# A routed-expert layer on one core: gate and up in one run, the search overlapped otherwise, the first index list for two experts

## The diff under test

Gate and up of an expert are computed in one run over all six hidden tiles, where it was two runs of three tiles with other work between them; a step is now gate and up, the next expert's transposes, and the down product of the expert before. ScalarE and VectorE handle both halves one after the other. The five index lists hold 2, 4, 4, 4 and 2 experts (they were four of 4); the last one is made in step 6. Shared units go chunk by chunk. The base product uses four PSUM banks in place of two, and its first one is done in round nine of the search, behind the transposes of the scores, which stood ahead of round one. The tie count adds tokens above the threshold with one matmul over a VectorE sum (`gts`), where it took eleven. Scores of the first chunk are computed one pair of tiles sooner, and a small activation loads the Sigmoid table ahead. The last expert's down product is not split in two any more, and signals its rows ahead of its rest. Three comparisons (`choice`) stand ahead of the expert loop, where four stood.

```diff
@@ -86,10 +86,13 @@
 F_LEN = 6 * TP
-GX = 4
 GC = 32
+LISTS = [(0, 2), (2, 6), (6, 10), (10, 14), (14, 16)]
 CHUNKS = [(0, 395), (395, 395), (790, N - 790)]
 UNITS = 9
+BASE_BANK = [4, 5, 1, 3]
+SCORE_BANK = [1, 3, 5]
 UNITS_BEFORE = [min(i + 1, UNITS) for i in range(ROUNDS + 1)]
 NCOL = 5
@@ -459,6 +469,12 @@
                 if q + 2 < NPAIR:
                     spectrum(q + 2)
+            for q in range(UNITS):
+                f, (c0, n) = q % 3, CHUNKS[q // 3]
+                pool.wait_ge(s["shu_done"], q + 1)
+                g_.tensor_tensor(hsT[:, f, c0:c0 + n], sg[:, q % 2, 0:n], ug[:, q % 2, 0:n],
+                                 ALU.mult).then_inc(s["shh_done"], 1)
             pool.wait_ge(s["st_out"], 1)
             own(g_.tensor_copy(Rv[:, :, :, 2], stok[:, :, :]))
             own.settle()
@@ -589,35 +599,39 @@
...
                 if q:
                     evac_x3(q - 1)
+                if q == 3:
+                    a_(warm[:, :], cst[:, C_SIG:C_SIG + 1], ACT.Sigmoid)
             evac_x3(NPAIR - 1)
             for c in range(3):
                 scored(c)
...
@@ -632,40 +646,39 @@
             act.wait_ge(s["shh_done"], UNITS)
             evac_lists(1)
-            act.wait_ge(s["shd_ps"], NT)
             gathered(0, 0)
             silu(0, 0)
+            silu(0, 1)
             gathered(1, 1)
-            silu(0, 1)
-            def copy_rest(e, k):
-                act.wait_ge(s["o_done"], e + 1)
+            def copy_rest(e, k, last=0):
+                act.wait_ge(s["o_done"], e + 1 + last)
                 for i in range(4):
                     ins = a_(rest[:, k, i * QD:(i + 1) * QD], rest_ps[i * QG:i * QG + RC, :], ACT.Copy)
                 ins.then_inc(s["rest_done"], 1)
             def step(e, k, last=False, group=None):
                 silu(e, 0)
+                silu(e, 1)
+                if not last:
+                    gathered(e + 1, 1 - k)
                 if group is not None:
                     evac_lists(group)
                 copy_rest(e - 1, 1 - k)
-                if not last:
-                    gathered(e + 1, 1 - k)
-                silu(e, 1)
             step(1, 1)
             step(2, 0)
             step(3, 1, group=2)
             step(4, 0)
             step(5, 1, group=3)
-            step(6, 0)
+            step(6, 0, group=4)
             with act.Fori(3, E // 2 - 1) as i:
                 step(i * 2 + 1, 1)
                 step(i * 2 + 2, 0)
             step(E - 1, 1, last=True)
-            copy_rest(E - 1, 1)
+            copy_rest(E - 1, 1, last=1)
         @block.vector
         def _(dve):
...
@@ -851,16 +864,19 @@
             Tb = bank[7][0:NP, TB0:TB0 + E].unsqueeze(1).to_broadcast([NP, NT, E])
             v.tensor_tensor(eqb[:, :, :], stok[:, :, :], Tb, ALU.is_equal).then_inc(s["eq_done"], 1)
             v.tensor_tensor(gtb[:, :, :], stok[:, :, :], Tb, ALU.is_gt).then_inc(s["eq_done"], 1)
+            dve.wait_ge(s["eq_done"], 2)
+            with nc.allow_low_precision(reason="counts of at most 11"):
+                v.tensor_reduce(gts[:, :], gtb[:, :, :].rearrange("p t e -> p e t"), mybir.AxisListType.X,
+                                ALU.add).then_inc(s["eq_done"], 1)
             base_add(0)
             dve.wait_ge(s["a_ps"], 1)
             flat = lambda x: x[:, :, :].rearrange("p t e -> p (t e)")
-            v.scalar_tensor_tensor(flat(selb), bank[1][0:NP, 0:NT * E], float(CAP), flat(eqb), ALU.is_le,
+            v.scalar_tensor_tensor(flat(selb), bank[0][0:NP, 0:NT * E], float(CAP), flat(eqb), ALU.is_le,
                                    ALU.mult).then_inc(s["seq_done"], 1)
             dve.wait_ge(s["seq_done"], 1)
             v.tensor_tensor(flat(selb), flat(selb), flat(gtb), ALU.add).then_inc(s["sel_done"], 1)
-            base_add(1)
             dve.wait_ge(s["c_ps"], 1)
-            v.tensor_tensor(flat(postok), bank[5][0:NP, 0:NT * E], flat(selb), ALU.mult).then_inc(s["pos_done"], 1)
+            v.tensor_tensor(flat(postok), bank[2][0:NP, 0:NT * E], flat(selb), ALU.mult).then_inc(s["pos_done"], 1)
             dve.wait_ge(s["pos_done"], 1)
             def choice(j):
@@ -888,20 +905,16 @@
                 dve.wait_ge(s["idx_done"], g + 1)
             choice(0)
+            for t in range(1, 5):
+                base_add(t)
+            read_idx(0)
             choice(1)
-            base_add(2)
-            base_add(3)
-            base_add(4)
-            base_add(5)
-            read_idx(0)
+            for t in range(5, 8):
+                base_add(t)
             choice(2)
-            base_add(6)
-            choice(3)
-            base_add(7)
-            base_add(8)
-            base_add(9)
+            for t in range(8, NT):
+                base_add(t)
             read_idx(1)
-            base_add(10)
             def hidden(e, k, hf):
                 dve.wait_ge(s["silu_done"], e * 2 + hf + 1)
@@ -918,6 +931,7 @@
             def step(e, k, pair=None, scat=None, group=None):
                 hidden(e, k, 0)
+                hidden(e, k, 1)
                 if pair is not None:
                     choice(pair)
                 if scat is not None:
@@ -925,17 +939,16 @@
                 outputs(e - 1, 1 - k)
                 if group is not None:
                     read_idx(group)
-                hidden(e, k, 1)
             hidden(0, 0, 0)
-            choice(4)
             hidden(0, 0, 1)
-            step(1, 1, 5)
-            step(2, 0, 6)
-            step(3, 1, 7, scat=32, group=2)
-            step(4, 0, scat=64)
+            choice(3)
+            step(1, 1, 4)
+            step(2, 0, 5)
+            step(3, 1, 6, scat=32, group=2)
+            step(4, 0, 7, scat=64)
             step(5, 1, scat=96, group=3)
-            step(6, 0, scat=128)
+            step(6, 0, scat=128, group=4)
             with dve.Fori(3, E // 2 - 1) as i:
                 step(i * 2 + 1, 1, scat=i * 64 - 32)
                 step(i * 2 + 2, 0, scat=i * 64)
@@ -1040,26 +1053,27 @@
                 c0, n = CHUNKS[c]
                 pe.wait_ge(s["x3T_out"], -(-(-(-(c0 + n) // NP)) // 2))
-                o = bank[c][:, 0:n]
+                o = bank[SCORE_BANK[c]][:, 0:n]
                 t_.matmul(o, g0, x3T[:, 0, c0:c0 + n], start=True, stop=False)
                 t_.matmul(o, g1, x3T[:, 1, c0:c0 + n], start=False, stop=True).then_inc(s["sc_ps"], 1)
-            channels(NPAIR - 2)
             pe.wait_ge(s["pool_const"], 2)
             scores(0)
+            channels(NPAIR - 2)
             channels(NPAIR - 1)
             scores(1)
             scores(2)
-            pe.wait_ge(s["sc_out"], 3)
-            for t in range(NT):
-                n = columns(t)
-                mm = t_.transpose(bank[7][0:n, t * E:(t + 1) * E], S[0:E, t * NP:t * NP + n], ident[0:E, 0:E])
-            mm.then_inc(s["st_ps"], 1)
+            def score_rows():
+                for t in range(NT):
+                    n = columns(t)
+                    mm = t_.transpose(bank[7][0:n, t * E:(t + 1) * E], S[0:E, t * NP:t * NP + n], ident[0:E, 0:E])
+                mm.then_inc(s["st_ps"], 1)
             def unit(q):
-                f, (c0, n) = q // 3, CHUNKS[q % 3]
+                f, (c0, n) = q % 3, CHUNKS[q // 3]
                 if q >= 2:
                     pe.wait_ge(s["shu_done"], q - 1)
                 G, U, c = bank[q % 2][:, 0:n], bank[2 + q % 2][:, 0:n], slice(c0, c0 + n)
@@ -1069,6 +1083,17 @@
                 t_.matmul(G, wsh[D2:P, k:k + P], x3T[D2:P, 1, c], start=False, stop=True)
                 t_.matmul(U, wsh[0:D2, k:k + P], x3T[0:D2, 0, c], start=False, stop=True).then_inc(s["shg_ps"], 1)
+            def base_product(t):
+                n = columns(t)
+                ps = bank[BASE_BANK[t % 4]]
+                pe.wait_ge(s["shh_done"], [(t * NP + n) <= c + w for c, w in CHUNKS].index(True) * 3 + 3)
+                if t >= 4:
+                    pe.wait_ge(s["base_done"], t - 3)
+                for f in range(FST):
+                    mm = t_.matmul(ps[0:n, 0:D], hsT[:, f, t * NP:t * NP + n], wsh[:, SD + f * D:SD + (f + 1) * D],
+                                   start=(f == 0), stop=(f == FST - 1))
+                mm.then_inc(s["shd_ps"], 1)
             pe.wait_ge(ld_sh, 16)
             unit(0)
             for i in range(ROUNDS):
@@ -1076,6 +1101,9 @@
                 t_.matmul(Jb, bo[:, :], cond[:, :], start=True, stop=True).then_inc(s["J_s"], 1)
                 for j in range(UNITS_BEFORE[i], UNITS_BEFORE[i + 1]):
                     unit(j)
+                if i == ROUNDS - 2:
+                    score_rows()
+                    base_product(0)
             pe.wait_ge(s["st_out"], 1)
             pe.wait_ge(s["T_s"], ROUNDS)
@@ -1094,13 +1122,14 @@
             def index_rows(g):
-                pe.wait_ge(s["oh_done"], (g + 1) * GX // 2)
+                a, b = LISTS[g]
+                pe.wait_ge(s["oh_done"], b // 2)
                 if g:
                     pe.wait_ge(s["idx_done"], g)
```

(134 more changed lines are left out.)

## The computation

```python
# b*l = 32*37 = 1184 tokens, d = 192, E = 16 experts, hidden 768, shared hidden 384
h = patch_embedding(x)                       # layer norm, matmul, layer norm, class token, positions
h = h + state_space(layernorm(h))            # long convolution, done by Fourier transforms
x = layernorm(h).reshape(n, d)
scores = sigmoid(x @ gate_weight.T)
capacity = ceil(n / E * TOP_K)               # 148
topk_score, topk_ids = top_k(scores.T, capacity)
xg = x[topk_ids]
gate = silu(einsum('ecd,efd->ecf', xg, Wg))
up = einsum('ecd,efd->ecf', xg, Wu)
out = einsum('ecf,edf->ecd', gate * up, Wd) * topk_score[..., None]
y = zeros((n, d)).at[topk_ids.reshape(-1)].add(out.reshape(-1, d))
shared = silu(x @ Ws_g.T) * (x @ Ws_u.T) @ Ws_d.T
return h + y + shared
```

## Baseline

| | before |
|---|---|
| median time, us | 298.66 |
| profiled execution, its own time, us | 300.29 |
| its span, us | 298.5 |
| PE / DVE / ACT / POOL busy, share of the span | 83 / 48 / 33 / 47% |
| PE busy in 144 to 283 us | 137.27 of 139.00 us |
| PE busy in 97.0 to 119.7 us / 119.7 to 144.0 us | 19.78 of 22.70 / 19.68 of 24.30 us |
| granted TensorE clock in these three stretches | 1.00 / 1.00 / 0.86 |
| gate and up, first pair / later pair / down rows x48, us | 0.45 / 0.25 / 2.09 |
| first gate matmul of two successive experts (chain), at us | 222.47, 231.24 |
| one round of the search, by VectorE's counts at 100.46 and 102.86, us | 2.40 |
| DMA busy share in 144 to 283 us | 0.71 |

### One profiled run, no edit

One profiled execution on the slowest core, in us unless ns is written; L12 is line 12 of the kernel. 1 busy time (PEld: TensorE's weight loads), 2 busy tenths in 40 slices (PEclk: granted clock), 3 DMA queues, 4 the chain that ended last, 5 costly groups with the idle time before them and its releaser, 6 DMA issues.

```text
span 298.5 us, 7361 instructions
## 1 busy us (share of the span) xinstructions
PE 247.9 (83%) x3085; PEld 193.3 (65%) x3085; DVE 142.6 (48%) x347; ACT 98.1 (33%) x237; POOL 139.6 (47%) x155
## 2 busy tenths in 40 slices
PE   0499946497779996967899999989999999999960
PEld 0498936142345442956688888878888888888840
DVE  1499979979832888357253452122122222222220
ACT  2797912733356333000123223123232232323220
POOL 4223662458952644005446535564555665552352
PEclk9999995759979999779999999999999999999995
DMA  7999793000120000001357867767778877787311
GB/s 214 301 310 341 246 343 133 9 0 1 58 71 2 0 0 0 2 17 55 97 164 182 218 232 222 240 144 231 248 212 246 246 201 205 240 254 191 82 17 16
DMA packets 17548, 44.72 MB, mean 150 GB/s; under 512 B 3018, under 2 KB 11332, under 8 KB 15476
## 3 DMA queue, kind: packets, MB, share of 16 engines
q1 hardware_dynamic: 12468, 40.08, 41.3%
q0 software_dynamic: 4352, 3.64, 8.0%
q10 hardware_dynamic: 704, 0.67, 0.9%
HBM read 40.67 MB, written 3.71 MB: 149 GB/s over the span
## 4 chain that ended last, share of the span: by engine, by line
PE 64%; DVE 16%; POOL 8%; DMA 5%; issue 4%; ACT 1%; POOLq 1%; SPq 1%; DVEq 0%; ACTq 0%
PE bank L1189 10%; PE fw L1171 10%; PE fw L1178 10%; PE fw L1173 8%; PE bank L1162 5%; DMA ring<-in_xtok 4%; PE bank L1122 3%; PE bank L1198 3%; DVE RA L868 2%; PE fw L1069 2%; PE fw L1067 2%; DVE st L685 2%; PE fw L1068 2%; DVE RB L754 2%; PE bank L1104 1%
## 5 line engine op out<-in xcount | busy, mean ns | idle before, releaser
L496 POOL DMA_INDIRECT out<-co,idn x32 | 48.3, 1510 | 60.4 <-DVE co L916 38.3
L908 DVE TENSOR_TENSOR conv<-conv,fw 128x444 f32<-128x444 f32 x32 | 19.7, 617 | 77.7 <-ACT conv L631 77.7
L487 POOL DMA_INDIRECT co<-x3d,idm x32 | 33.9, 1059 | 31.6 <-DVE scs L887 18.5
L1171 PE MATMUL fw<-conv,ring 128*128 128x148 f32 x192 | 43.2, 306 | 0.6 <-ACT conv L626 0.6
L631 ACT ACTIVATE conv<-fw 128x444 f32<-128x444 f32 x32 | 17.3, 542 | 69.7 <-PE fw L1180 69.7
L1173 PE MATMUL fw<-conv,ring 128*128 128x148 f32 x192 | 39.8, 289 | 0.0
L1189 PE MATMUL bank<-ring,conv 128*32 128x192 f32 x768 | 34.6, 328 | 0.0
L1178 PE MATMUL fw<-conv,ring 64*128 64x148 f32 x192 | 32.6, 303 | 0.0
L1180 PE MATMUL fw<-conv,ring 64*128 64x148 f32 x192 | 32.6, 303 | 0.0
L1171 PEld LDWEIGHTS fw<-conv,ring 128*128 128x128 f32 x192 | 29.7, 189 | 3.5 <-issue 2.3
L1173 PEld LDWEIGHTS fw<-conv,ring 128*128 128x128 f32 x192 | 30.3, 190 | 0.0
(11 more groups left out here) (178 smaller groups left out, 421.3 us busy)
## 6 DMA issues: line engine op xcount, KB each, us to landing
ring<-in_Wexp SPq DMA_DIRECT2D x16, 1152.0 KB, 5.9
ring<-in_Wexp SPq DMA_DIRECT2D x16, 576.0 KB, 3.8
RA<-in_xT SPq DMA_DIRECT2D x2, 1344.0 KB, 16.4
ring<-in_xtok SPq DMA_DIRECT2D x2, 672.0 KB, 9.2
ring<-in_xtok SPq DMA_DIRECT2D x1, 1344.0 KB, 18.4
RA<-in_xT SPq DMA_DIRECT2D x1, 1008.0 KB, 19.5
wsh<-in_Wsh SPq DMA_DIRECT2D x1, 864.0 KB, 15.5
x3d<-u SPq DMA_DIRECT2D x5, 168.0 KB, 2.1
```

The source lines that it names most:

```text
L487: g_.indirect_dma_start(out=xg[0:n, e % 2, hf, :], out_offset=None, in_=x3d, in_offset=row_list(idm[0:n, e, hf:hf + 1])).then_inc(gath[e % ...
L496: g_.indirect_dma_start(out=out_rows, out_offset=row_list(idn[0:n, e, hf:hf + 1]), in_=ob[0:n, e % 2, hf, :], in_offset=None, compute_op=A ...
L908: v.tensor_tensor(hT[:, k, 3 * hf:3 * hf + 3, :].rearrange("p f c -> p (f c)"), sg[:, hf, :], bank[2 * hf + 1][:, 0:3 * CAP], ALU.mult).th ...
L1171: t_.matmul(G[:, c], w[:, WG + a:WG + a + P], xgT[:, k, 0, :], start=(f == 0), stop=False, skip_group_check=True)
```

## A guess before measuring

The serial route from the scores to the first expert and the expert loop, with TensorE back to back, set the time. 298.7 - 8.7 (route) - 3.2 (loop and tail) + 1 (burst) = 287.8 us; predicted 287.5 us, range 283.0 to 292.0.

## On the chip

New time over old: 0.9667, so faster.

The changed kernel takes 289.94 us (median of four runs, 288.27 to 290.93) against 298.56 us: a ratio of 0.9667, with a 95% interval of 0.9616 to 0.9717. Ratios compare undisturbed runs alone, so a kernel's median need not be its ratio times the median before. The profiled pair has spans of 298.5 and 286.5 us, 12.0 us apart, more than the medians, since runs of the changed kernel lie up to 3 us apart and the profiled one is the shortest of its four, while the profiled execution before, 300.29 us, is one of the longest of its kernel.

A forecast was written before the change was run, and what follows sets the result against it.

The forecast's parts named there:

- the route from the scores to the first expert: Serial stretch from scores through search, ties, comparisons and gather to the first expert: about 8.7 us saved in sum.
- Scores, transposes and table sooner: Before the first search round: TensorE's answer comes at 94.4 instead of 97.09, a gain of 2.7 us.
- Ties counted with one matmul and no base product ahead: After the search: tie count no longer waits for a base product, one matmul replaces eleven; 2 us saved.
- One comparison ahead of the first list, three ahead of the loop, four banks for the base rows: Before the first expert transpose: fewer VectorE comparisons, and four base banks taking waits away; 4 us saved.
- One run of gate and up: Expert loop: a second start drops out, about 0.45 us of each 8.77 us expert, 6.6 us in all.
- the fifth list: Expert loop: the added fifth index list costs 1.2 us, set against the loop's saving.
- Tail: End of kernel: expert 14's down product comes after all of expert 15's gate and up, 2.2 us later.
- The burst of weights: Expert loop: weights requested together land in 7.7 to 8.9 us against a slack of 8.3; 1 us cost.
- The way by which the forecast said it could end slower: Expert loop: burst lands in over 10.5 us, period 9.5 us, end 300 us; slower by over 1%: 0.03.

The follow-up runs named there:

- second comparison: The changed kernel once more, unaltered, timed against the kernel before on another chip: 288.62 us, ratio 0.9651.
- the old head put back: Changed kernel with score transposes ahead of round one again, first-chunk scores after the next channels, no early Sigmoid table load: ratio 0.9762.

## Review

### Why the prediction was right on the whole, and which steps missed

The forecast was 287.5 us (its sum gives 287.8) with a range of 283 to 292; measured were 289.94 us and, in a second comparison, 288.62 us (ratios 0.9667 and 0.9651). Direction and place were right; the sizes of several terms were off, in both directions.

**Main cause: the route from the scores to the first expert got shorter.** In the profiled pair the first expert transpose moved from 144.14 to 133.23 us, 10.9 of the 12.0 us between the spans. With the old expert loop put back and all the rest left in, the kernel still took 0.972 of the time before (0.9681 to 0.9758), 8.4 us less in the same comparison. The first expert could not start until a serial chain of scores, threshold, ties, comparisons, index list and gather had run, while the experts' work behind it is a full TensorE: all that the chain loses, the end gains. The forecast had 8.7 us for this. From the first forward transform to the first expert transpose the kernel before took 87.47 us and five traces of kernels with the new route 77.1 to 78.6, so 8.9 to 10.4 us less; the profiled pair is the upper end.

- *Scores, transposes and table sooner: 2.7 us forecast.* The first answer of the search came 3.9 us earlier (97.09 to 93.20), 0.55 of it already there at the first forward transform (56.67 to 56.12). Of the 3.3 us left, 1.9 belong to the moves, so the term was too large: with the old head put back alone, the first answer came 38.99 us after that transform, against 37.08. The other 1.4 us are granted clock. It was 0.58 and 0.56 from 86 to 90 us in the one trace before, and the first two score products took 1.55 us there; with the old head put back it was 1.00, and a pair of the same size took 0.84. Why it fell there is not shown.
- *Ties counted with one matmul and no base product ahead: 2 us forecast.* From the first answer to the first comparison 27.88 us were left of 29.45, so 1.6 us; over seven traces with the same code here it is 0.5 to 1.7 us. The lower granted clock (0.52 from 118 to 120 us, close to the lower of the two levels, 1.2 GHz) moved with the work: before, it met the first running count (ten matmuls in 1.14 us) and not the second (0.67), after, the second (1.14) and not the first (0.68). The second count also had to wait for the base product that stands ahead of it in both kernels: it started 0.7 us after its selection stood (118.45 to 119.15), where before it was 0.2 us, since the selection is now ready sooner.
- *One comparison ahead of the first list, three ahead of the loop, four banks for the base rows: 4 us forecast.* From the first comparison to the first expert transpose it fell from 17.60 to 12.15 us, 5.5 us. With lists of four put back alone the first gather started 1.9 us later and this stretch grew to 14.94 us. The term was too small, for it counted the comparisons and gave little to the base rows: before, TensorE waited 3.5 us for VectorE to free one of two banks, after not at all. How the rest of the term divides between lists and four banks was not run apart.
- *One run of gate and up: 6.6 us, less 1.2 for the fifth list.* This term was too large. Up to expert 15 the loop brought 4.1 us where the weights were asked for apart (133.56 us before, 129.50), not 5.4. An expert takes 8.37 us, or 8.42 to 8.45 from expert 7 on, against 8.77. The forecast took this saving as one first pair of 0.45 us, of which only 0.20 lie above a later pair; a half of gate and up has slow places at its change to 64 rows and at its end too (0.34 and 0.23 us between starts where others have 0.25 and 0.12), so that the size came near by luck. Its 6.6 us also count more than the fourteen steps up to expert 15. But the first step brought nothing: 6.39 us against 6.17, since gate and up of expert 1 now comes right behind the transposes and waits 0.54 us for ScalarE to copy them, which the second half of expert 0 used to cover. And the loop's jump now costs 0.4 us three times: it stands behind 96 short matmuls of the down product, where it stood behind gate and up. With the loop written out these gaps went away ahead of experts 9 and 11. The fifth list cost 0.9 us.
- *Tail: 2.2 us forecast, 2.2 measured.* From expert 15's first gate matmul to the scaled result of expert 14: 5.47 us before, 7.70 after. What follows took 15.3 and 15.0 us.
- *The burst of weights, gate and up weights of one expert asked for right behind the down weights of the one before: 1 us forecast, 1.0 in the traces.* In the changed kernel TensorE waited 0.68 us ahead of expert 6 in one trace and 0.92 us ahead of expert 5 in the other, each time until 0.09 us after the last of that expert's weights landed. With gate and up weights asked for early and apart from the down weights these waits were gone and the stretch up to expert 15 took 129.50 us in place of 130.48. The kernel's time does not show it: 0.965 of the time before, and 0.9651 with the burst.

The sum came close because a route priced 1.7 us too low in the profiled pair met a loop priced 1.3 us too high. Of these 1.7 us, 1.4 are the granted clock of one trace, which nothing in the forecast foresaw; that is luck. Against the two medians, the total was 2.4 and 1.1 us too optimistic.

The way by which the forecast said it could end slower, weights that land too late in each expert, occurred now and then and not in each: they landed in 5.3 to 9.0 us in the changed kernel's first trace, and in up to 9.7 us with TensorE's loop written out, where the one expert concerned waited 2.25 us.

What stays open: runs of the changed kernel lie 3 to 4 us apart. Part of this is in the stretch behind the search, where the same code took 3.7 to 5.0 us from the running count to the positions, according to how long the granted clock stays near 0.5. Late weights are another part, 0.7 to 4.4 us in a trace; what makes them late in one execution and not in the next is not shown. Gaps of 0.6 to 1.5 us inside the matmuls of one expert, in three traces of altered kernels, have no cause that the traces show.

### What to carry to other kernels

Look first for the serial chain that stands between two full stretches of the busiest engine: a microsecond off it was worth a microsecond here, whereas 0.4 us off each expert, some 5 us in all, ended as 0.8 us from the first gate matmul to the tail in the profiled pair (137.55 to 136.76), after jumps, a lost overlap, late weights, a fifth list and a later tail were paid. When two pieces of work are merged, ask what their separation used to cover: here it was a copy of 0.42 us, a loop's jump and the time between two requests for weights. When a profile says that an engine waits for nothing it shows, look at when the data landed that the next instruction reads: here four of five such gaps in one trace were late weights. And when a wait is shortened, look for the second one behind it; at the first expert transpose the gather's second half had landed at 132.85 us and the last base row was added at 133.17.

### What the runs showed of the hardware that was not expected

- A loop's jump on TensorE can be free or cost 0.4 us: no gap in the kernel before, behind gate and up; 0.39 to 0.41 us behind 96 short matmuls. In both traces the sequencer spends 0.6 to 0.7 us on five steps around the jump (211.52 to 212.16 us after); before, matmuls issued earlier were still running meanwhile. The Trainium skill, "Runtime: NRT & Kernel Launch", section "Instruction fetch mechanics", says that a taken branch to code outside the current window of two pages, of 256 instructions each, makes the engine wait for a fetch, and that kernels therefore prefer full unrolling. Here a turn of the loop is some 590 TensorE instructions, and no packet of the instruction queue moved between 211.2 and 267.1 us of the changed kernel's trace, across three jumps. The measurement decides: these gaps are not fetches. Nor does a run show a gain from unrolling: written out, the loop gave 0.975 against 0.9651, with instruction packets up from 17 to 24.
- The granted clock fell to 0.52 in the stretch from 118 to 120 us, after TensorE had been busy for 1.01 us of 114 to 116 and 1.41 of 116 to 118, although it was then busy without a break. It was at 1.00 again from 122 us. The same ten matmuls of a running count took 0.68 us before the fall and 1.14 in it. In the kernel before, the clock also fell at about 86 us, and with the same order of work put back it did not, after nearly the same idle time (1.20 and 1.25 us). The windows of the changed kernel:

```profile
116.00:118.00 2.00, 1.41 (x17) 1.34 (x18) 1.49 (x5) 0.00 (x0) 1.82 (x3) 1.00 0.00 0
118.00:120.00 2.00, 2.00 (x13) 1.87 (x12) 0.42 (x2) 0.00 (x0) 0.00 (x0) 0.52 0.03 8
120.00:122.00 2.00, 2.00 (x14) 1.97 (x13) 1.26 (x2) 0.00 (x0) 0.00 (x0) 0.63 0.00 0
122.00:124.00 2.00, 2.00 (x30) 1.61 (x28) 1.73 (x4) 0.00 (x0) 0.00 (x0) 1.00 0.00 0
```

- Weights asked for in one burst moved at 324 GB/s with all DMA engines full, and the engines then rested at a share of 0.10. The same burst landed in 5.3 us at one expert and in 9.0 at another of one trace. Spread out, the requests kept TensorE from waiting for weights at all, and the kernel's time stayed the same within its scatter.
